# The stages around two graph-attention loops, rebuilt: adjacency laid out transposed, scores as extra columns of the main products, score rows and maximum made inside the loop

### Which function is being tuned?

```python
def _L0_gnn_ref(x, adj, W_seq, a1, a2, W_out, b_out):          # H = 16 heads, DH = 32
    seq = (x @ W_seq).reshape(N, H, DH)
    score1 = jnp.einsum('nhd,d->hn', seq, a1)
    score2 = jnp.einsum('nhd,d->hn', seq, a2)
    scores = jax.nn.leaky_relu(score1[:, :, None] + score2[:, None, :], negative_slope=0.2)
    scores = scores + (1.0 - adj)[None, :, :] * MASK_VAL
    attn = jax.nn.softmax(scores, axis=-1)
    hidden = jnp.einsum('hij,jhd->ihd', attn, seq).reshape(N, D_IN)
    return jax.nn.elu(hidden @ W_out + b_out)
def _L1_gnn_ref(x, adj, W, a1, a2, W1, b1, W2, b2, W3, b3, W4, b4):   # 8 heads of 64
    Wh = jnp.einsum('nf,hfd->hnd', x, W)
    e = leaky_relu(einsum('hnd,hd->hn', Wh, a1)[:, :, None] + einsum('hnd,hd->hn', Wh, a2)[:, None, :], 0.2)
    e = jnp.where(adj[None] > 0, e, NEG)
    h = jax.nn.elu(jnp.einsum('hnm,hmd->hnd', jax.nn.softmax(e, axis=-1), Wh))
    ...                                                          # heads side by side, then four dense layers
h = jnp.maximum(_layernorm(x, axis=-1), 0.0)
x = x + _L0_gnn_ref(h, adj, ...)
h = jnp.maximum(_layernorm(x, axis=-1), 0.0)
x = x + _L1_gnn_ref(h, adj, ...)
```

### What was edited?

The host lays out the adjacency matrix transposed and in blocks, the weights also transposed, and the two score vectors as a block matrix of 32 columns. The score vectors are folded into the weights by 16 TensorE matmuls, and the folded columns stand beside the weights: `split_scored` makes values and scores in one product of two halves of 272 columns. The mask comes straight from the loaded blocks by a ScalarE copy; rows without neighbours are found by OR-ing a block and counting on TensorE. Score rows are turned and spread every four tiles, and the maximum over all scores is taken by a reduction and one matmul at the end of the transform. In attention the first head's values are split in two parts, four tiles ahead of the rest, and the mean of the values is made from VectorE sums in the second unit. The middle stage transposes the values without the copy by GpSimd, and splits its weights in four steps. Loops of the two stages are written out.

```diff
-def score_matmul(nc, out, left, wa_parts):
-
-
-    n = len(left)
-    for k in range(n):
-        high = (out[:, 0:2 * SC], left[k][0], wa_parts[:, k, :, :].rearrange("p a c -> p (a c)"))
-        low = (out[:, 0:SC], left[k][1], wa_parts[:, k, 0, :])
-        for at, stationary, moving in ((high, low) if k < n - 1 else (low, high)):
-            last = nc.tensor.matmul(at, stationary, moving, start=(k == 0 and at is high[0]),
-                                    stop=(k == n - 1 and at is high[0]))
-    return last
-
-
-def take_scores(nc, to, sums):
-
-    return nc.vector.tensor_reduce(to, sums[:, 0:2 * SC].rearrange("p (a c) -> p c a", a=2), AX.X, ALU.add)
...
-                nc.gpsimd.memset(mean_w, 1.0 / N).then_inc(lifted, 1)
-            pool.wait_ge(neg_ready, 1)
-            nc.gpsimd.partition_all_reduce(g[:, :], gm[:, 0:H], P, RMAX).then_inc(max_ready, 1)
...
-            act.wait_ge(sc_turned, 1)
-            act.activation(s_rows[:, :], ps[:, 0, :], ACT.Copy).then_inc(s_rows_ready, 1)
-            act.wait_ge(sc_turned, 2)
-            act.activation(first_row(0), first_sums(0), ACT.Copy).then_inc(s1_begun, 1)
...
+            def split_first(n):
+
+                tiles = (slice(0, FIRST), slice(FIRST, NT))[n]
+                for c in range(3):
+                    if c:
+                        dve.wait_ge(weighted, WEIGHT_STEPS * n + c)
+                    weigh(0, 0, c, tiles).then_inc(weighted, 1)
+                if MT:
+                    dve.wait_ge(weighted, WEIGHT_STEPS * n + 3)
+                    cut_at = sum(CH * k < FIRST for k in m_chunks)
+                    negate(0, *((0, cut_at), (cut_at, MT // CH))[n]).then_inc(weighted, 1)
+                dve.wait_ge(weighted, WEIGHT_STEPS * (n + 1))
+                dve.sem_inc(parts_ready, 1)
...
+                    if mean is not None and not before and 2 <= n < 6:
+                        cols = slice(H // 4 * D1 * (n - 2), H // 4 * D1 * (n - 1))
+                        nc.vector.tensor_reduce(v_sum[:, cols], v[:, :, cols].rearrange("p t c -> p c t"), AX.X,
+                                                ALU.add).then_inc(v_summed, 1)
...
-            nc.vector.tensor_reduce(gm[:, 0:H], sc[:, :, S2:S2 + H].rearrange("p t h -> p h t"), AX.X,
-                                    ALU.max).then_inc(neg_ready, 1)
...
+            nc.vector.tensor_tensor(sh[:, :, :], sc[:, :, S2:S2 + H], gb, ALU.subtract).then_inc(shifted, 1)
+            dve.wait_ge(neg_ready, 1)
             take_shift(0, 0)
-            dve.wait_ge(sc_turned, 2)
-            nc.vector.tensor_copy(first_row(1), first_sums(1)).then_inc(s1_begun, 1)
-            dve.wait_ge(max_ready, 1)
-            gb = g[:, :].unsqueeze(1).to_broadcast([P, NT, H])
-            nc.vector.tensor_tensor(sh[:, :, :], sc[:, :, S2:S2 + H], gb, ALU.subtract).then_inc(shifted, 1)
-            nc.vector.tensor_tensor(zr[:, :, :], sc[:, :, 0:H], gb, ALU.add).then_inc(shifted, 1)
-            dve.wait_ge(shifted, 2)
-            nc.vector.tensor_scalar(zr[:, :, :], zr[:, :, :], 0.0, None, ALU.max).then_inc(shifted, 1)
+            dve.wait_ge(dve_shift, 1)
+            compare(0, 0, 0, 0)
+            dve.wait_ge(exps, 2)
+            split_first(0)
+            head(0, 0, first=True)
             dve.wait_ge(exps, 3)
-            split_values(0, 0, range(4))
-            for b in range(2):
-                head(0, b, first=True)
+            head(0, 1, first=True)
...
-            for gq in range(NT // per):
-                last = nc.tensor.transpose(ps[:, 0, rows(gq)],
-                                           sc[:, per * gq:per * gq + per, :].rearrange("p t c -> p (t c)"),
-                                           ident[:, :])
-            last.then_inc(sc_turned, 1)
-            pe.wait_ge(s_rows_ready, 1)
-            for l in range(per):
-
-                last = nc.tensor.matmul(psum[:, F + GQ * P * l:F + GQ * P * (l + 1)],
-                                        ident[:, l * SC:l * SC + 1].to_broadcast([P, P]), s_rows[:, 0:GQ * P],
-                                        start=True, stop=True)
-            last.then_inc(sc_turned, 1)
-            if mean is not None:
+            pe.sem_inc(group_free, NG)
+
+            def take_mean():
                 pe.wait_ge(lifted, 2)
-                pe.wait_ge(s_rows_ready, 1)
-                for jt in range(NT):
-                    last = nc.tensor.matmul(ps[:, 0, :], mean_w,
-                                            v[:, jt, :].rearrange("p (h d) -> p h d", d=D1)[:, :, 0:D],
-                                            start=(jt == 0), stop=(jt == NT - 1))
-                last.then_inc(mean_summed, 1)
+                pe.wait_ge(v_summed, 4)
+                for h in range(H):
+                    last = nc.tensor.matmul(ps[:, h, 2 * W3:2 * W3 + D], inv_n[:, 0:1].to_broadcast([P, P]),
+                                            v_sum[:, h * D1:h * D1 + D], start=False, stop=False)
+                last.then_inc(mean_made, 1)
...
-def attention_vectors(nc, tag, H, D, HA, w, w_parts, a_bc, prod, wa, wa_parts, sem, loads):
...
+def turn_scores(nc, to, sc, g, ident):
+
+
+    per = P // SC
+    return nc.tensor.transpose(to[:, rows(g)], sc[:, per * g:per * g + per, :].rearrange("p t c -> p (t c)"), ident[:, :])
+
+
+def spread_row(nc, to, s_rows, g, ident):
+
+
+    for l in range(P // SC):
+        last = nc.tensor.matmul(to[:, rows(l)], ident[:, l * SC:l * SC + 1].to_broadcast([P, P]), s_rows[:, rows(g)],
+                                start=True, stop=True)
+    return last
+
+
+def split_scored(nc, out, left, w_parts):
+
+
+    n = len(left)
+    for kt in range(n):
+        lh, ll = left[kt]
+        for q in range(2):
+            nc.tensor.matmul(out[:, q, 0:WQ], lh, w_parts[0][:, kt, q, :], start=(kt == 0), stop=False)
+            nc.tensor.matmul(out[:, q, 0:WQ], lh, w_parts[1][:, kt, q, :], start=False, stop=False)
+        for q in range(2):
+            last = nc.tensor.matmul(out[:, q, 0:WQ], ll, w_parts[0][:, kt, q, :], start=False, stop=(kt == n - 1))
+    return last
+
...
+            load_x(0)
+            sp.dma_start(a_blk[:, :, :], a_dram.rearrange("(k p) c -> p k c", p=P)).then_inc(wa_loaded, 16)
+            sp.dma_start(wt[:, :, :], wt_dram.rearrange("(k p) f -> p k f", p=P)).then_inc(wa_loaded, 16)
+            load_x(1)
+            for k in range(2):
+                sp.dma_start(w[:, 2 * k:2 * k + 2, :], w_dram[2 * P * k:2 * P * (k + 1), :].rearrange("(a p) f -> p a f", p=P)
+                             ).then_inc(w_loaded[k], 16)
+            load_x(2)
+            load_adj(0)
+            load_x(3)
+            for u in range(1, NT):
+                load_adj(u)
+                if u + 3 < NT:
+                    load_x(u + 3)
...
+            def take(t):
+                act.wait_ge(summed, t + 1)
+                act.activation(sc[:, t, :].rearrange("p (q h) -> p q h", q=2), out_banks(t % 2)[:, :, QF:WQ],
+                               ACT.Copy).then_inc(s_out, 1)
+                act.activation(vh[:, t, :, 0:D].rearrange("p (q h) d -> p q h d", q=2),
+                               out_banks(t % 2)[:, :, 0:QF].rearrange("p q (h d) -> p q h d", d=D),
+                               ACT.Copy).then_inc(v_out, 1)
+
+            def to_mask(u):
+                b, q = u // 4, u % 4
+                act.wait_ge(adj_loaded[u % 4], 16 * (u // 4) + 16)
+                act.activation(mask[:, 4 * q:4 * q + 4, block_of(b)], adj[:, u % 4, :, :], ACT.Copy,
+                               scale=float(ONE8)).then_inc(masked, 1)
+
+            def empty_rows(b):
+                act.wait_ge(counted, b + 1)
+                act.activation(e_row[:, block_of(b)].bitcast(fp8), ps[:, 6, :], ACT.Relu, bias=1.0,
+                               scale=-1.0, saturate=False).then_inc(e_ready, 1)
...
+            act.wait_ge(wa_summed, 1)
+            act.activation(w_parts[0][:, :, :, QF:WQ], ps[:, 7, 0:KT * SC].rearrange("p (k q c) -> p k q c", q=2, c=S2),
+                           ACT.Copy).then_inc(wa_high, 1)
+            for k in range(KT):
+                act.wait_ge(w_loaded[k // 2], 16)
+                act.activation(w_parts[0][:, k, :, 0:QF], w[:, k, :].rearrange("p (q f) -> p q f", q=2),
+                               ACT.Copy).then_inc(w_high, 1)
+                if k == 0:
+                    high(0)
+            for s in range(1, NT + 1):
+                if s < NT:
+                    high(s)
+                to_mask(s - 1)
+                if s >= 6 and s % GROUP == 2:
+                    take_rows(s // GROUP - 1)
+                    empty_rows(s // GROUP - 1)
+                if s >= 7 and s % GROUP == 3:
+                    take_row(s // GROUP - 1)
+                take(s - 1)
+            take_rows(3)
+            take_row(3)
+            empty_rows(3)
...
+            def join(b):
+                dve.wait_ge(masked, 4 * b + 4)
+                if b:
+                    dve.wait_ge(counted, b)
```

(198 more changed lines are left out.)

766 lines of the change are left out of this document (343 added, 423 removed).

### Where does the old version spend its time?

One profiled execution on the slowest core, in us unless ns is written; L12 is line 12 of the kernel. 1 busy time (PEld: TensorE's weight loads), 2 busy tenths in 40 slices (PEclk: granted clock), 3 DMA queues, 4 the chain that ended last, 5 costly groups with the idle time before them and its releaser, 6 DMA issues. The chain is left out here.

```text
span 1200.6 us, 32090 instructions
## 1 busy us (share of the span) xinstructions
PE 1115.5 (93%) x13949; PEld 1059.3 (88%) x13949; DVE 1004.6 (84%) x1118; ACT 844.7 (70%) x723; POOL 70.9 (6%) x77
## 2 busy tenths in 40 slices
PE   2996999999999999999589999999999999997597
PEld 2895999999999999999478886999999999997485
DVE  6886999999999999998797649799899899895653
ACT  4785999999999999993223329666966966951342
POOL 4110000000000000000311100000000000000600
PEclk9999899999999999999799999999999999998799
DMA  7652301111111011110122201100001000002202
GB/s 298 238 201 84 89 38 37 37 37 38 37 37 38 37 37 37 38 37 2 36 71 70 78 28 55 36 2 37 36 2 37 36 2 37 1 2 86 108 35 105
DMA packets 24704, 68.91 MB, mean 57 GB/s; under 512 B 6277, under 2 KB 7562, under 8 KB 19722
## 3 DMA queue, kind: packets, MB, share of 16 engines
q1 hardware_dynamic: 24586, 67.09, 15.8%
HBM read 58.49 MB, written 8.59 MB: 56 GB/s over the span
## 5 line engine op out<-in xcount | busy, mean ns | idle before, releaser
L586 PE MATMUL ps<-a0parts,a0t_buf 128*128 128x99 bf16 (+1 forms) x4096 | 449.2, 225 | 13.7 <-DVE a0t_buf L361 10.5
L272 ACT ACTIVATE a0t_buf<-s,a0shift 128x2048 int8<-128x2048 f32 x222 | 422.9, 1989 | 12.5 <-PE ps L587 10.5
L586 PEld LDWEIGHTS ps<-a0parts,a0t_buf 128*128 128x128 fp8e4 x4096 | 384.1, 97 | 16.2 <-issue 15.4
L586 PE MATMUL ps<-a1parts,a1t_buf 128*128 128x195 bf16 x2048 | 361.8, 250 | 1.1 <-DVEq L478 1.1
L587 PE MATMUL ps<-a1parts,a1u_buf 128*128 128x195 bf16 x2048 | 361.8, 250 | 0.0
L272 ACT ACTIVATE a1t_buf<-s,a1shift 128x1024 int8<-128x1024 f32 x249 | 260.4, 1134 | 1.5 <-ACT a1shift L256 1.0
L587 PE MATMUL ps<-a0parts,a0u_buf 128*128 128x99 bf16 x2560 | 241.1, 208 | 0.0
L587 PEld LDWEIGHTS ps<-a0parts,a0u_buf 128*128 128x128 fp8e4 x2560 | 235.8, 96 | 0.0
L587 PE MATMUL ps<-a0parts,mask 128*128 128x99 bf16 x1536 | 215.6, 208 | 0.0
L586 PEld LDWEIGHTS ps<-a1parts,a1t_buf 128*128 128x128 fp8e4 x2048 | 197.5, 96 | 1.9 <-issue 1.9
L587 PEld LDWEIGHTS ps<-a1parts,a1u_buf 128*128 128x128 fp8e4 x2048 | 197.1, 96 | 0.0
(11 more groups left out here) (180 smaller groups left out, 1387.7 us busy)
## 6 DMA issues: line engine op xcount, KB each, us to landing
s<-s_rows SPq DMA_DIRECT2D x22, 1024.0 KB, 4.8
t_adj<-in_adj SPq DMA_DIRECT2D x16, 1024.0 KB, 4.9
t_xs<-in_x SPq DMA_DIRECT2D x16, 256.0 KB, 2.6
m_xs<-in_x SPq DMA_DIRECT2D x16, 256.0 KB, 2.6
x<-m_xs SPq DMA_DIRECT2D x16, 256.0 KB, 2.0
p_x<-x SPq DMA_DIRECT2D x4, 1024.0 KB, 9.0
out<-p_x SPq DMA_DIRECT2D x4, 1024.0 KB, 4.3
t_w<-in_L_gnn_W_seq SPq DMA_DIRECT2D x4, 256.0 KB, 5.6
```

The source lines that it names most:

```text
L272: act.activation(t_buf[:, half, jt, :].bitcast(i8), s1[:, b, half * QN:(half + 1) * QN], ACT.Sign, bias=shift[:, 0, b, jt:jt + 1], scale=- ...
L586: nc.tensor.matmul(out_t, t_tile, t_values, start=(jt == 0 and first_in_bank), stop=False)
```

### How fast was the old version?

| | before |
|---|---|
| time, median of 3 | 1202.31 us (1200.4 to 1202.63) |
| profiled execution, its own time | 1202.43 us |
| its span in the profile | 1200.6 us |
| TensorE matmuls (PE) busy | 1115.5 us, 93% |
| TensorE weight loads (PEld) busy | 1059.3 us, 88% |
| VectorE (DVE) busy | 1004.6 us, 84% |
| ScalarE (ACT) busy | 844.7 us, 70% |
| GpSimd (POOL) busy | 70.9 us, 6% |
| DMA | 68.91 MB, mean 57 GB/s |

### What did the forecast say?

The prediction took TensorE to set the pace, with gains only in the two transform stages and the seams: 9+12-8+7+6+4-5+8 = 33 us off 1202.3 gives 1169 us, range 1152 to 1184.

### Did it help?

Change in run time: -1.7%.

The changed kernel takes 1181.57 us (median of 4, 1179.82 to 1181.79) against 1202.1 us of the kernel before beside it: ratio 0.9828, 95% interval 0.9811 to 0.9845, 20.5 us or 1.7% less. The forecast was 1169 us, 33 us less, with a range of 1152 to 1184.

What follows compares the result with a forecast made beforehand.

Steps and rivals of the forecast that it cites:

- The first transform's loop: First transform's loop: fewer TensorE instructions bring a tile from 4.87 to about 4.3 us, 9 us less in 16 tiles.
- The feared way to slower: Products in both transforms: weight loads don't hide behind short matmuls, 87 us more, 1256 us; chance of slower 0.05.
- Its start: Start of the first transform: weight vectors leave VectorE, so the product starts near 14 us, 12 us less.
- The middle: Middle stage: about 6 us less at its start without VectorE's weight vectors and GpSimd's staging, 4 us less in its loop.
- The seams: Transform ends to attention: first, 8 us back and 7 less; second, 5 us more in the tail and about 8 less.
- The failed step: First head of attention after the first seam: VectorE does the remaining comparing and splitting there and loses about 3 us.

### Why was the prediction right in direction and too large in the sum?

The main cause of the result: the two rebuilt stages and the seams behind them (from a transform's last product to the first attention matmul) gave 43.8 us, and 27.8 us came back in the attention loops, about 27 of them in their first heads, because work was moved there from the stage ahead onto engines that had no slack at that point. The prediction allowed 3 us for this. Undoing two single steps took back 5.7 and 10.3 us, so 16.0 of the 27.8 are shown by runs; the cause of the other 11.8 is read from the traces.

That the time, forecast as 1169 us, fell inside the range of 1152 to 1184 was partly luck: 6.6 of the 22.6 us between the profiled executions come from the final stage, on which the prediction put nothing. Without them the kernel would have been near 1188 us.

- **The first transform's loop: right, and under-priced.** The forecast was 9 us from fewer TensorE instructions a tile. From first product to the last matmul of the last tile it went from 79.4 us (26.5 to 105.9) to 63.1 us (19.6 to 82.7), 16.3 less. With 2 of 16 adjacency transposes a tile alone the kernel before had its first attention matmul 7.6 us earlier, with half of the score matmuls alone 7.2 us. In both, VectorE was then busy 27.87 of 30 us, about 4.2 us a tile, while a tile of the changed kernel takes 3.94 us; so by this working, which no run tried by itself, the gain needs VectorE's lighter loop as well, 43.2 us busy in place of 63.2.
- **The short matmuls hide their loads.** The feared way to slower, load and multiplication one after the other at 0.25 us, did not happen: 272 columns with a load come every 0.125 us, a product of 24 in 3.0 us.
- **Its start: too large.** Forecast 12 us; the first product came at 19.6 in place of 26.5 us, 7.0 less. Folding the score vectors into the weights moved to TensorE, 32 matmul records in 7.03 us (8.03 to 15.06), ahead of the first product.
- **The middle: near as a sum, wrong in its parts.** Forecast 6 us less at the start and 4 in the loop, 10 in all; measured 7.5. The first product there came later after the stage's start, 8.3 us against 5.9, behind a fold of 6.88 us on TensorE; from there to the last product it took 119.1 us against 129.0, 9.9 less, of which TensorE's busy time is 8.2 (113.4 us against 121.6).
- **The seams: right for the first, under-priced for the second.** From the last product to the first attention matmul the kernel went from 16.5 to 13.6 us in layer 0 (forecast 2 less, 10 won and 8 given back, without the loss in the first head) and from 20.6 to 10.4 us in layer 1 (forecast 3 less, 8 won and 5 given back). For the first seam the prediction counted a pause of 10.5 us brought to 6, with 3 us lost, as 7 us less; that holds only for the whole seam of 16.5 us. The pause itself went from 10.5 to 8.4 us. For the second it had the mean's matmuls end at 732.4 us after 11.3 us; they ran until 735.0, 13.9 us.
- **The failed step: what the first heads give back.** The prediction said that VectorE "loses about 3 us" in layer 0 and nothing in layer 1; it measured 9.1 and 18.7 us. In layer 0 ScalarE stood 7.11 us between two comparisons, since one exponential (of a ratio that scales a head's sums at its end) stands in its order ahead of comparisons that TensorE needs, and its input is made by VectorE late. With that exponential behind the last comparison the stage went from 467.3 to 461.6 us, 3.4 over the 458.2 of before. That is the size that was forecast for VectorE, which now splits most of the first head's values inside the loop; whether the splitting costs it was not tried by itself. The Trainium skill, "PSUM — Partial Sum Buffer", section "Engine vs sequencer instructions", says that the queues of ScalarE, VectorE and GpSimd are strictly first in, first out; the trace agrees, with those 7.11 us in which no later comparison was started.
- **In layer 1 it was the mean.** The mean of the values, for rows without neighbours, was 16 TensorE steps, 13.9 us in the seam. It became four VectorE sums of 3.7 us, 14.8 us in a stretch in which VectorE has next to no idle time (54.8 of 56.0 us busy), ahead of the emptying of the accumulators; TensorE stood 8.09 us for that, and behind this stop it ran 4.1 us at a granted clock of 0.50. With sums over 2 tiles instead of 16 the stop is gone and the stage went from 388.6 to 378.3 us. Most of the remaining 8.4 us over before lie in its first 16 us, about 6.7 us by the count of matmuls, an estimated 3.0 of idle time, as VectorE does there what had been done ahead, and 3.7 of lower clock; no run changed one of these alone. In sum the seam won 10.2 us and the first head lost 18.7.
- **Not foreseen: the final stage, 6.6 us less without a change.** With GpSimd's additions of the last bias left out of the kernel before, it went from 94.6 to 81.1 us. In the kernel with the late exponential and the short sums together, it was 92.5 us instead of 88.0, which hid that the two edits nearly add up in their own stages. The stage's length varies with how VectorE's subtractions meet the additions: the long ones took 10.2 us over their usual time before the change, 5.2 after it and 8.5 with both edits. Why the first load landed, and the additions began, 5.8 us after the stage's start after the change and 10.4 us before it, stays open.

The measured 20.5 us and the 22.6 us between the two profiled spans differ by 2.1 us: the profiled execution of the changed kernel was its fastest, 1179.82 us. The 43.8, 27.8 and 6.6 us are those of the profiled executions.

### What carries over to other kernels?

Work that is moved out of a seam is free only if the engine that takes it has idle time in the stretch where it lands, so look up that engine's row for the first round of the loop and not for its mean: cutting four sums to an eighth gave 10.3 us, in a head in which VectorE was full. In an engine's program order, put an operation whose input comes late behind everything that others wait for: moving one exponential shortened its stage by 5.7 us. When a loop is bound by one engine, see how full the next one is: with most of TensorE's transposes left out VectorE was at 93%, and the whole rebuild, which lightened VectorE too, shortened the loop by 16.3 us. Price an instruction by the distance to the next start and not by its row: eight transposes lasted 0.61 us, but TensorE's next start came 0.42 to 0.46 us after theirs.

### What did the runs show of the hardware?

GpSimd slows VectorE. While GpSimd added in the final stage (18.97 us in all), VectorE subtractions with two inputs in SBUF took up to 5.0 us instead of 0.69, and subtractions with one input in PSUM kept their time, 0.68 us each. The first fence line is of before, the others are of after:

```profile
1130.84 5.03 DVE L1190 TENSOR_TENSOR p_o<-p_o 128x512 fp32r<-128x512 f32 x1 [3.18 <-ACT p_o L1167]
...
1095.83 18.97 POOL L1240 TENSOR_TENSOR p_x<-p_x,s 128x2048 f32<-128x2048 f32 x4 [400.79 <-DMA p_x<-x]
...
1097.40 1.28 DVE L1278 TENSOR_TENSOR p_enc<-ps,p_enc 128x512 fp32r<-128x512 f32 x2
1103.26 2.23 DVE L1284 TENSOR_TENSOR p_o<-p_o 128x512 fp32r<-128x512 f32 x1 [4.58 <-ACT p_o L1261]
1106.00 4.40 DVE L1284 TENSOR_TENSOR p_o<-p_o 128x512 fp32r<-128x512 f32 x1 [0.51 <-ACT p_o L1261]
```

The Trainium skill, "GPSIMD Engine Reference", section "1. Specifications", says that GpSimd shares its SBUF interfaces with VectorE and contends with instructions that have two SBUF inputs; the trace agrees, with 4.40 us against 0.69 for two SBUF inputs and no change for one in PSUM.

The reduction over far-apart elements was slow here: 2080 values, each 2112 bytes from the next in its sum, took 3.70 us, while the emptying of 1560 values from PSUM took 1.78 us and an elementwise operation on 2080 values 2.32 us. Whether the distance makes it so was not tried by itself.

TensorE's clock at the start of a loop followed what it did before. After 8.08 us of idle time the first attention matmuls of layer 1 ran at a granted clock of 0.50, which is 1.2 GHz, from 701.4 to 705.8 us; before the change the mean's matmuls had kept the engine busy until 1.07 us ahead of the loop, and it began at 1.00. Layer 0 began at 0.50 in both kernels, behind 10.48 us of idle time before and 8.41 after.

```profile
701.40:705.80 4.40, 4.39 (x28) 3.92 (x29) 4.33 (x3) 0.18 (x1) 0.00 (x0) 0.50 0.26 104
```
